# A four-layer graph network: every engine's loop written out with constants

**Profiler page.** One profiled execution on the slowest core, in us unless ns is written; L12 is line 12 of the kernel. 1 busy time (PEld: TensorE's weight loads), 2 busy tenths in 40 slices (PEclk: granted clock), 3 DMA queues, 4 the chain that ended last, 5 costly groups with the idle time before them and its releaser, 6 DMA issues. The chain is left out here.

```text
span 6764.4 us, 114499 instructions
## 1 busy us (share of the span) xinstructions
PE 4369.9 (65%) x20838; PEld 3184.2 (47%) x20838; DVE 3967.9 (59%) x13563; ACT 3527.3 (52%) x9054; POOL 4046.6 (60%) x4449
## 2 busy tenths in 40 slices
PE   1222229997436666677776979996658882067785
PEld 0111114453225555566665758885547772034443
DVE  4444435666768887444444456665467773087776
ACT  0111114445858888555555545554646662058887
POOL 2777777773566664333332746665736665747776
PEclk9999999998557777888888989998779996589998
DMA  5222226544966666566666869996659993034443
GB/s 197 44 44 44 44 41 121 126 132 153 284 178 206 207 209 204 186 214 216 218 218 209 293 221 349 353 355 221 195 173 320 318 317 96 9 98 132 132 132 98
DMA packets 789947, 1235.12 MB, mean 183 GB/s; under 512 B 254262, under 2 KB 398078, under 8 KB 788152
## 3 DMA queue, kind: packets, MB, share of 16 engines
q1 hardware_dynamic: 641608, 1015.13, 45.0%
q0 software_dynamic: 148208, 218.65, 14.1%
HBM read 580.93 MB, written 656.29 MB: 183 GB/s over the span
## 5 line engine op out<-in xcount | busy, mean ns | idle before, releaser
L486 POOL DMA_INDIRECT g_got<-rows,srcb x588 | 586.2, 997 | 559.1 <-DVE g_diff L2165 419.1
L486 POOL DMA_INDIRECT g_seen<-sd,srcb x588 | 566.2, 963 | 251.8 <-issue 191.8
L486 POOL DMA_INDIRECT g_got<-rows,hidx x588 | 589.4, 1002 | 179.2 <-issue 178.9
L2336 PE MATMUL g_pY<-g3w,g_dT 128*128 128x512 f32 (+1 forms) x1568 | 550.5, 506 | 0.0
L486 POOL DMA_INDIRECT l_got<-x,edge_idx x393 | 373.1, 949 | 243.2 <-DVE l_bu L1398 138.3
L640 PE MATMUL e_psT<-ident,e_acc 128*128 128x128 f32 x196 | 92.7, 473 | 627.7 <-DVE e_acc L595 627.7
L665 ACT ACTIVATE e_attv<-e_logit,batt 128x1 f32<-128x1 f32 x196 | 57.7, 294 | 755.8 <-DVE e_logit L582 755.8
L486 POOL DMA_INDIRECT e_xs<-in_x,e_slot x392 | 379.9, 969 | 119.4 <-issue 109.1
L1550 PE MATMUL g_bank<-g2d,g_hx 128*128 128x264 f32 x1568 | 408.6, 390 | 0.0
L2336 PEld LDWEIGHTS g_pY<-g3w,g_dT 128*128 128x128 f32 x1568 | 303.0, 198 | 219.4 <-issue 202.2
L640 PEld LDWEIGHTS e_psT<-ident,e_acc 128*128 128x128 f32 x196 | 35.7, 182 | 743.2 <-DVE e_acc L595 390.2
(11 more groups left out here) (514 smaller groups left out, 15258.1 us busy)
## 6 DMA issues: line engine op xcount, KB each, us to landing
g_pre<-home_pre SPq DMA_DIRECT2D x198, 264.0 KB
rows<-g_h SPq DMA_DIRECT2D x198, 256.0 KB
rows<-l_hh SPq DMA_DIRECT2D x98, 512.0 KB, 3.6
turned<-l_hhT SPq DMA_DIRECT2D x98, 512.0 KB, 4.4
g_hx<-turned SPq DMA_DIRECT2D x98, 512.0 KB
rows<-g_hh SPq DMA_DIRECT2D x98, 512.0 KB
turned<-g_hhT SPq DMA_DIRECT2D x98, 512.0 KB, 5.1
accd<-g_acc SPq DMA_DIRECT2D x196, 256.0 KB
```

The source lines that it names most:

```text
L486: return pool.indirect_dma_start(dst, None, table, bass.IndirectOffsetOnAxis(idx, 0))
L2336: last = pe.matmul(to, dT[:, k % 2, kb, t * P:(t + 1) * P], rhs, start=(kb == 0), stop=(kb == KB - 1))
```

**Old kernel.**

- time, median of 3 runs: 6764.5 us (6762.54 to 6764.67)
- the profiled execution: time 6766.35 us, span 6764.4 us
- granted TensorE clock, mean: 0.862
- instructions in the trace: 114,499
- busy, share of the span: PE 65%, DVE 59%, ACT 52%, POOL 60%
- instruction queues: q14: 99 packets, 0.81 MB; q8: 32 packets, 0.52 MB
- last two pieces of work (POOL, `out` scatters, outside loops): 0.98 us each, 0.30 us of "issue" before each

**Task.**

```python
edge_index = jnp.stack([src, dst])
# L0: gated messages, summed by destination, GRU update, batch norm over the nodes
x = _layernorm(x + _L0_gnn_ref(x, edge_index, ...), axis=-1)
# L1: relu(segment_sum(x[src], dst) @ W.T + b)
x = _layernorm(x + _L1_gnn_ref(x, edge_index, ...), axis=-1)
# L2: layer norm, messages scaled by degrees, cat([hn, message]) @ W.T + b
x = _layernorm(x + _L2_gnn_ref(x, edge_index, ...), axis=-1)
# L3: three attention layers (4, 4 and 6 heads), each
#   out = segment_sum(h[src] * softmax_over_dst(e), dst) + b, then elu(out + x @ sW + sb)
x = _layernorm(x + _L3_gnn_ref(x, edge_index, ...), axis=-1)
```

**Modification.**

`turns` and `weave` no longer make a loop. Every place of every stage is written out in Python, in the same order in each engine's stream; every counter is a number, so a wait is on a constant, a column of a table is a fixed address, and a DMA's address is fixed. No operation, buffer, wait or order of one engine's operations is otherwise changed.

```diff
 def turns(eng, count, ring, stages, step=None, per=0, start=0, tail=()):
-    lags = max(lag for _, lag in stages)
-    first, peel = start // ring, -(-lags // ring)
-    def whole(i, k, edge):
+    places = max([count + lag for _, lag in stages] + [at + 1 for at, _ in tail])
+    for place in range(start, places):
         for f, lag in stages:
-            back, slot = divmod(k - lag, ring)
-            if not edge or start <= ring * (i + back) + slot < count:
-                f(i + back, slot)
-    for i in range(first, first + peel):
-        for k in range(ring):
-            whole(i, k, True)
-    with eng.Fori(first + peel, count // ring) as i:
-        if step:
-            step.loop(i - (first + peel), int(per * ring))
-        for k in range(ring):
-            whole(i, k, False)
...
+            if start <= place - lag < count:
+                f(*divmod(place - lag, ring))
+        for at, f in tail:
+            if at == place:
+                f()
...
-BODY = 8
 def weave(eng, stages, step=None, tail=()):
...
-    with eng.Fori(start, end) as r:
-        if step:
-            step.loop(r - start, per)
-        for q in range(BODY):
-            whole(r, q, False)
...
+    for place in range(places):
         for f, offset, stride, first, count, _ in stages:
+            j, left = divmod(place - offset, stride)
+            if left == 0 and 0 <= j < count:
+                f(*divmod(first + j, RG))
+        for at, f in tail:
+            if at == place:
+                f()
```

More of the change, by code:

```diff
@@ L393, in turns @@
 def turns(eng, count, ring, stages, step=None, per=0, start=0, tail=()):
-    if start == count:
-        return
-    lags = max(lag for _, lag in stages)
-    first, peel = start // ring, -(-lags // ring)
-    def whole(i, k, edge):
-        for f, lag in stages:
-            back, slot = divmod(k - lag, ring)
-            if not edge or start <= ring * (i + back) + slot < count:
-                f(i + back, slot)
-    for i in range(first, first + peel):
-        for k in range(ring):
-            whole(i, k, True)
-    with eng.Fori(first + peel, count // ring) as i:
-        if step:
-            step.loop(i - (first + peel), int(per * ring))
-        for k in range(ring):
-            whole(i, k, False)
-    if step:
[L417 to L424, removed]
+    places = max([count + lag for _, lag in stages] + [at + 1 for at, _ in tail])
+    for place in range(start, places):
+        for f, lag in stages:
+            if start <= place - lag < count:
[3 more added lines that the diff above has]
+                f()
 def prime(eng, *sems):
@@ L445, in tile_upto @@
     return PER * RG * i + (PER * b + t + 1 + PER * RG)
-BODY = 8
 def weave(eng, stages, step=None, tail=()):
-    def whole(r, q, edge):
+    places = max([offset + stride * count for _, offset, stride, _, count, _ in stages] + [at + 1 for at, _ in tail])
+    for place in range(places):
         for f, offset, stride, first, count, _ in stages:
[L457 to L466, removed]
-        for q in range(BODY):
-            whole(r, q, True)
-    per = sum(int(BODY // stride * steps) for _, _, stride, _, _, steps in stages)
-    with eng.Fori(start, end) as r:
-        if step:
-            step.loop(r - start, per)
-        for q in range(BODY):
-            whole(r, q, False)
[L475 to L482, removed]
+            j, left = divmod(place - offset, stride)
[4 more added lines that the diff above has]
+                f()
 def gather(pool, dst, table, idx):
```

**Forecast.** The prediction bounded each stage by its own engine: POOL for edges, PE for GRU, VectorE for layer 1, DMA from 4000 to 5500 us. Layer 1's 50 us and the mixed stages' 30 gave 6764 - 80, about 6684; predicted 6685 us, range 6600 to 6762.

**Outcome.** New time over old: 0.9916, so faster.

| | before | after |
|---|---|---|
| time, median | 6764.6 us (6762.5 to 6771.6, 4 runs) | 6709.0 us (6705.5 to 6712.1, 4 runs) |
| ratio | | 0.9916, 95% interval 0.9899 to 0.9933 |
| profiled execution | time 6766.35, span 6764.4 us | time 6705.52, span 6703.7 us |
| instructions in the trace | 114,499 | 88,323 |
| instruction queues | 131 packets, 1.33 MB | 511 packets, 5.65 MB |

The account below looks back on a forecast made before the run.

Parts of the forecast that it names:

- the mixed stages: Layer 2, the first GAT layer's start and the third GAT layer, four engines at 0.6 to 0.85: 30 us less, an estimate.
- the part before layer 1: Edge stage limited by POOL at 4.5 us a step, GRU stage by PE with 467 of 500 us busy: no gain.
- In layer 1 a wait on a register leaves 0.15 us, a constant one 0.04.: Layer 1, VectorE: gap between an operation and its reader on the same engine, 0.15 us in the loop, 0.04 outside loops.
- three rows that carried the sum: Layer 1, three VectorE waits of 28.2, 25.2 and 12.2 us over 332 times: 13 us left, 52 us go.
- the smaller ones: Layer 1, VectorE's smaller waits: some 10 us go, beside the 52 us of the three large waits.
- 62 us of idle time go, and 50 come, since ScalarE is nearly as busy.: Layer 1, VectorE over eight tenths busy: 62 us of waits go, 50 us expected as gain because ScalarE is nearly as busy.
- From 4000 to 5500 us the DMA engines are the limit, and the GRU stage is TensorE's; nothing comes there.: DMA 0.91 and 0.94 busy in two of three stretches; GRU stage (1000 to 1500 us) PE's, 467 of 500 busy: no gain.
- The edge stage keeps its 4.5 us a step.: Edge stage, about 250 to 1150 us, POOL's: 0.30 us gaps before gathers and scatter-adds are not the register's, so no gain.
- Fetching the written-out code could cost half a microsecond 200 times.: Strongest way to slower: instruction-fetch stalls in the limiting engine undo the gain and add 20 us, 6785 us; slower 0.12.

**Why the prediction came near, and which of its steps missed.**

The forecast was 6685 us (6600 to 6762), faster; measured 6709 us. Of the 24 us between them layer 1 holds 12, the mixed stages 15 and the part before layer 1, put at nothing, 8; the second attention layer, put at nothing too, gave 12 back.

**Main cause.** Of the 56 us most were idle time of VectorE in front of operations whose column of a table was picked by a register. With only those columns made fixed in layers 1 to 3 and all loops, branches and register waits kept, the kernel took 6708.3 us (0.9907 of the kernel before), with everything written out 6709.0 us (0.9916), though the first issued 113,223 instructions and the second 88,323. The two do not gain in the same places: the fixed columns gave 27.5 us in layer 1 and 23.2 in layer 2, writing out 37.6 and 12.7. In layer 1, from the end of each VectorE operation to the start of the next, 32 us went with the columns fixed and 48 us with everything written out. So there about two thirds are the columns, and one third is the loop's turn and the waits on registers. With everything written out, three operations on such columns shed 20.0, 9.8 and 11.8 us, in part of the first for the loop's turn.

```profile
L1385 DVEq FUSED_REGOPS  x84: 57/57/57, 2010.7 to 2640.4; - x84
...
L597 DVE COPY e_slot<-edge_idx x196: 156/163/317, 130.7 to 995.5; 128x2 int32 x192, 128x2 int32<-128x2 int32 x4
L597 DVEq FUSED_REGOPS  x192: 57/64/64, 138.4 to 991.0; - x192
```

In front of the second step of the running sum (L1385) the register operation carries the wait for the first step. It begins 0.04 us behind that step's end, and L1385 0.11 us after it: 0.15 us. With the column fixed the step carries the wait itself and begins 0.035 us behind the first one. The copy of the edge indices (L597) reads a register-held column too, but its register operation waits for nothing and runs beside the operation in front. This copy never left VectorE idle, and it begins 0.08 us before its predecessor's end with the register and without. One line of layer 2 (L1840) shows both. It runs twice in a row with such a column, the first time behind a wait and the second time not: the first moved from 0.133 to 0.035 us behind its predecessor, the second did not move.

**"In layer 1 a wait on a register leaves 0.15 us, a constant one 0.04."** That register arithmetic ahead of small operations costs time was right; the price was put on the wrong rows. The 0.15 us from the batch statistics to their aggregate, 28.2 us in the list of waits, is 0.14 us after the change as well; it belongs to that pair of operations. The comparison was of two different operations: the 0.04 us came from a multiplication behind a multiplication. The same number stood in front of the second step of the running sum, and there it did fall, to 0.04 us, but it fell as well with the wait still on a register and only the column fixed. Two of the three rows that carried the sum (25.2 and 12.2 us) really went, for the column and, in the larger part of the first, for the turn of the loop and the waits on registers. The third did not. A store into a register-held column, listed at 8.7 us among the smaller ones, went with 11.8 us. That the errors nearly cancelled was luck.

**"62 us of idle time go, and 50 come, since ScalarE is nearly as busy."** The stage gave 38 us. The idle time that went, 48 us, is close to the forecast, but 10 us came back as longer operations, a term that the forecast did not have. Of these, 8.6 us are one copy of 128x2 numbers of the gathered rows. Its rows in layer 1 before, after, and with VectorE's stream of layer 1 alone written out:

```profile
L1397 DVE COPY l_bc<-l_got x94: 152/164/1758, 1970.5 to 2672.9; 128x2 f32<-128x2 f32 x94
...
L1352 DVE COPY l_bc<-l_got x94: 150/316/1745, 1978.2 to 2643.9; 128x2 f32<-128x2 f32 x94
...
L1409 DVE COPY l_bc<-l_got x94: 153/513/951, 1982.6 to 2650.2; 128x2 f32<-128x2 f32 x94
```

A copy took over 0.2 us 5 times of 99 before, 68 times after and 78 times in the third kernel. In the last two, all but two and all but one of these began while an addition of GpSimd (`l_au`) was running and ended 0.02 to 0.04 us after it. So the earlier VectorE came to this copy while GpSimd was still adding, and the copy ended only with the addition. With VectorE's stream alone written out the copy took 21 us more than before, and the stage came only 34 us earlier although 51 us of idle time had gone. ScalarE was not what held VectorE back: VectorE's waits for it in this stage come to 2 us before and after.

**"The mixed stages give 30 us more."** By stage the change gave 13 us in layer 2, 4 in the first attention layer's start and a loss of 2 in the third one, 15 in all, half of the forecast. That 12 more came from the second attention layer is luck. The reason given, four engines at 0.6 to 0.85, does not hold for layer 2, where VectorE was 0.45 busy and GpSimd 0.34. What counts there is that TensorE waits for VectorE's running sum, before and then with the columns fixed:

```profile
PE l_pT L1774 <- DVE l_acc L1825: 228.0, 94, 15.6
...
PE l_pT L1774 <- DVE l_acc L1825: 215.7, 94, 15.7
```

The third attention layer gave nothing (+2), though its two running-sum steps lost 16.0 and 6.1 us of idle time in the list of waits. VectorE waits of that stage, before:

```profile
DVE g_diff L2165 <- DMA g_got<-rows,hidx: 74.4, 78, 1.8
DVE g_acc L2186 <- DVE g_weighed L2176: 16.0, 59, 0.4
...
DVE g_weighed L2176 <- ACT g_heads L2395: 6.8, 19, 0.6
DVE g_acc L2188 <- DVE g_acc L2186: 6.1, 39, 0.2
```

and after:

```profile
DVE g_diff L2120 <- DMA g_got<-rows,hidx: 95.9, 78, 2.5
DVE g_weighed L2131 <- ACT g_heads L2350: 14.2, 31, 1.4
```

The 22.1 us came back as 21.5 us more of waiting for the gathered rows and 7.4 us more for ScalarE. VectorE at 0.80 busy is not the limit there.

**"From 4000 to 5500 us the DMA engines are the limit, and the GRU stage is TensorE's; nothing comes there."** Wrong for the second attention layer (5017 to 5561 us), which came 12 us earlier at a DMA share of 0.94. A share of that size did not mean that transfers alone set the pace. From 4091 to 5017 us, 2 us, the step held. The GRU stage came out 9.6 us longer, but 9.2 us longer also where its code was unchanged and only VectorE's stream of layer 1 was written out, so this need not be the change's.

**"The edge stage keeps its 4.5 us a step."** The gap of 0.30 us in front of each of GpSimd's operations held to the tenth, in loops and out. But the stage got slower: +4 us here, +8.8 us with that stage alone written out, where the kernel took 6775.9 us against 6767.4. VectorE now reaches its wide 16-bit comparison 0.05 us or more ahead of GpSimd's second gather in 74 of 192 steps, where it was 1 before; 69 of those 74 gathers took over 1.0 us, against 4 of the 118 others. The same is true with VectorE alone written out (73 of 78, and none of 114), which rules out GpSimd's own written-out code as the cause. The longer gathers add up to 6.8 us by the page (379.9 to 386.7 us). The Trainium skill, SBUF — State Buffer, "Who interferes with whom", says that VectorE in its two-port mode, which such comparisons can enter, and GpSimd take one shared port pair in turn, whoever issues first holding it for a whole instruction. By that rule the gather should be late only when the comparison is already running, and the trace agrees with that in most steps. It does not show a gather held for the whole comparison: the gathers took 0.05 to 0.14 us longer, where 0.19 to 0.27 us of the comparison were left.

**"Fetching the written-out code could cost half a microsecond 200 times."** Instruction packets rose from 131 to 511, and no stretch shows such stalls; the one loss that could be pinned down was the collision. The Trainium skill, Runtime: NRT & Kernel Launch, "Instruction fetch mechanics", says that straight code is fetched ahead of its use and that crossing a block is mostly hidden. The trace agrees in so far as 380 more packets went with 56 us less.

**What stays open.** With VectorE's streams alone written out the kernel took 6730.1 us, 38 us less than before, against 56 us with the other four engines' written out too (the intervals of the ratios overlap); which of them matters was not tried. Fixed columns with all loops kept gave 59 us, so the difference is not the price of those loops; in part it is collisions, as the copy of layer 1 took 13 us more with VectorE alone written out than with all. Layer 2 came 23 us earlier with fixed columns and loops but 13 us with everything written out and 7 us with VectorE's streams alone. All three shed the idle time before the columns there; in the last two it came back in one wait of VectorE for ScalarE (`l_hsd` for `l_he`, 436.5 us before, 439.3 with fixed columns, 458.7 with all written out, 462.9 with VectorE's streams alone). Why ScalarE came later is not known. That the collision makes the edge loss rests on which gathers are slow; no run moved the comparison alone by enough to bring the loss back.

**What to carry to other kernels.**

Look at which operations stand behind their predecessor by more than their like do elsewhere in the same trace, and compare like with like before blaming a wait. Where one operation depends on the one before it, keep register arithmetic out of the place between the two: three such operands per turn were worth 30 us of 732 here. The share of busy time does not tell where this pays: layer 2 gained 23 us from it with VectorE at 0.45 busy, and the third attention layer nothing with VectorE at 0.80. An engine that gets earlier by a tenth of a microsecond can land on its neighbour's work, so look at the durations of both, not only at the gaps.

**What the runs showed of the hardware that was not expected.**

- A VectorE operation on a column at a register-held place began 0.15 us behind the predecessor it waited for, 0.035 us with the place fixed. Where it did not wait for its predecessor, it began 0.08 us before the other's end, with the register and without.
- In layer 1 the first step of the running sum, with a fixed column, began 0.62 us behind its predecessor after a loop's turn, 0.04 to 0.11 us in the loop's other places, and 0.025 us written out.
- The wait for the engine's own last operation is 0.14 to 0.15 us behind batch statistics and 0.04 us behind a step of the running sum, whether its value is a register's or a constant.
- A VectorE copy of 128x2 numbers takes 0.16 us. Of the 78 that took over 0.2 us with VectorE's stream of layer 1 written out, 77 had begun while GpSimd was adding two arrays and ended 0.02 to 0.04 us after it, after up to 0.95 us.
- A GpSimd gather of 0.95 us took mostly 1.00 to 1.09 us when a 128x392 16-bit comparison of VectorE had begun 0.05 to 0.13 us before it (69 of 74), and seldom over 1.0 us when it had begun later (4 of 118).
- Writing out all loops moved 5.65 MB of instructions in place of 1.33 MB, at 0.3% of the DMA engines' span.
